# Six chunks made ahead instead of five, and a threshold search over six passes instead of five

### What does this kernel compute?

```python
def _L0_attn_ref(x, qkv_w, qkv_b, proj_w, proj_b, rel_bias):   # x: 2 x 4096 x 512
    xw = x.reshape(B, nW, W, D)                                # windows of 64 rows
    qkv = (xw @ qkv_w + qkv_b).reshape(B, nW, W, 3, H, hd)     # 16 heads of 32
    attn = jnp.einsum('bnqhd,bnkhd->bnhqk', q, k) * scale + _rel_pos_bias(rel_bias, W)[None, None]
    out = jnp.einsum('bnhqk,bnkhd->bnqhd', jax.nn.softmax(attn, axis=-1), v)
    return out.reshape(B, S, D) @ proj_w + proj_b

def _L0_ffn_ref(x, Wg, W1, W2, W3):                            # 8 experts, hidden size 1024
    scores = (x_flat @ Wg.T).T
    top_vals, token_idx = jax.lax.top_k(scores, capacity)      # capacity 1024 of 8192 rows
    token_w = jax.nn.softmax(top_vals, axis=-1)
    xg = x_flat[token_idx]
    h = jax.nn.silu(jnp.einsum('eic,ehc->eih', xg, W1)) * jnp.einsum('eic,ehc->eih', xg, W3)
    y = jnp.einsum('eih,ech->eic', h, W2) * token_w[..., None]
    return jnp.zeros_like(x_flat).at[token_idx.reshape(-1)].add(y.reshape(-1, c))

xn = _layernorm(x)
x = x + _L0_attn_ref(xn, ...) + _L0_ffn_ref(xn, ...)
```

### What does the change do?

FAR goes from 11 to 10 and LEAD from 7 to 9. Chunks 10 to 15 are made ahead instead of 11 to 15; they are loaded in passes 1 to 6 and turned and scored in passes 2 to 7, instead of passes 4 to 8 and 5 to 9. The search begins in pass 9 instead of pass 10. The slots, which were all of n = 1 to 5 in order, come from a list: three rounds in pass 9, four a pass (n = 2 to 5) in passes 10 to 12, the last in pass 13 at n = 2, where n = 4 and 5 stay with the room and the base. Slot n = 1 is used no more, and n = 3 not in pass 13. TensorE's wait for the scores ahead of a slot is left out where the slot holds no round.

```diff
-FAR = 11
-LEAD = 7
+FAR = 10
+LEAD = 9
 HUNT = FAR - 1
...
+        PLACES = [(HUNT, n) for n in (3, 4, 5)] + [(c, n) for c in range(HUNT + 1, NCH - 3) for n in (2, 3, 4, 5)]
+        PLACES += [(NCH - 3, n) for n in (2, 4, 5)]
+
         def slot(c, n):
 
-
-            return 5 * (c - HUNT) + n - 3
+            return PLACES.index((c, n)) if (c, n) in PLACES else -1
...
                 if c < HUNT or c == NCH - 1:
                     return
                 i = slot(c, n)
-                pe.wait_ge(s_ready, G * c + (0, 0, 0, 1, 2, 3)[n])
+                if i >= 0 or c == NCH - 2:
+                    pe.wait_ge(s_ready, G * c + (0, 0, 0, 1, 2, 3)[n])
                 if 1 <= i <= READ_BASE:
                     pe.wait_ge(bank_read, i)
```

### What did one profiled run look like?

How to read it: one execution, slowest core, us unless ns; L and a number is a source line. 1 busy time by engine, 2 the same in 40 slices (tenths; PEclk the granted TensorE clock), 3 DMA queues, 4 the chain that set the end, 5 groups by cost and what they waited for, 6 DMA issues and landing times.

```text
span 1985.7 us, 39569 instructions
## 1 busy us (share of the span) xinstructions
PE 1944.6 (98%) x16755; PEld 1573.3 (79%) x16755; DVE 1155.4 (58%) x1657; ACT 647.7 (33%) x953; POOL 594.8 (30%) x410
## 2 busy tenths in 40 slices
PE   8999999999999999999999999999999999999998
PEld 7778777777777777778788888888888888888886
DVE  7666778887678887767454345344543463435321
ACT  4333333333243442423333232332332323323321
POOL 2445544554444454542211220212012202121111
PEclk9999999999999999999999999999999999999999
DMA  7344455656533322234443343532433335324311
GB/s 202 109 130 130 131 170 173 164 159 183 131 102 86 86 81 78 68 102 142 108 133 86 80 107 89 127 80 59 135 85 78 103 93 127 79 59 137 64 22 22
DMA packets 170608, 213.61 MB, mean 108 GB/s; under 512 B 31712, under 2 KB 103776, under 8 KB 170464
## 3 DMA queue, kind: packets, MB, share of 16 engines
q1 hardware_dynamic: 143456, 152.82, 27.1%
q0 software_dynamic: 14336, 33.56, 9.6%
q10 hardware_dynamic: 12672, 25.17, 3.5%
HBM read 127.08 MB, written 51.38 MB: 90 GB/s over the span
## 4 chain that ended last, share of the span: by engine, by line
PE 51%; DVE 1%; SPq 1%; ACT 0%; issue 0%; DMA 0%; POOL 0%; POOLq 0%
PE ps_e L59 17%; PE ps_e L61 17%; PE ps_e L60 17%; SPq L199 1%; PE ps_e L159 1%; DMA raw<-in_w 0%; ACT w_hi L1772 0%; DVE xn L1893 0%; DVE w_lo L1887 0%; DVE hm L1919 0%; DVE xgt_lo L1898 0%; DVE x_f L147 0%; DVE hot_more L147 0%; DVE hot_v L137 0%; POOL out_rows L1736 0%
## 5 line engine op out<-in xcount | busy, mean ns | idle before, releaser
L59 PE MATMUL ps_e<-xgt_hi,w_hi 128*128 128x512 f32 x1024 | 401.0, 392 | 0.1
L60 PE MATMUL ps_e<-xgt_lo,w_hi 128*128 128x512 f32 x1024 | 398.4, 389 | 0.0
L61 PE MATMUL ps_e<-xgt_hi,w_lo 128*128 128x512 f32 x1024 | 398.3, 389 | 0.0
L1919 DVE TENSOR_TENSOR hm<-ps_e,silu 128x512 f32<-128x512 f32 x128 | 88.4, 691 | 453.3 <-PE ps_e L61 452.6
L1736 POOL DMA_INDIRECT out_rows<-x_res,idx x64 | 100.7, 1573 | 428.5 <-ACT x_res L1804 414.7
L61 PEld LDWEIGHTS ps_e<-xgt_hi,w_lo 128*128 128x128 f32 x1024 | 192.2, 188 | 40.2
L60 PEld LDWEIGHTS ps_e<-xgt_lo,w_hi 128*128 128x128 f32 x1024 | 192.3, 188 | 38.9
L59 PEld LDWEIGHTS ps_e<-xgt_hi,w_hi 128*128 128x128 f32 x1024 | 192.2, 188 | 39.0 <-DVE xgt_lo L1898 0.3
L188 POOL DMA_INDIRECT x_in<-xn_rows,idx x64 | 77.3, 1208 | 477.0 <-DVE idx L180 304.3
L59 PE MATMUL ps<-xt_hi,wqk_hi 128*128 128x512 f32 x512 | 208.0, 406 | 3.3 <-POOL xt_lo L540 1.6
L1792 ACT ACTIVATE h_hi<-hm 128x512 fp32r<-128x512 f32 x128 | 81.0, 632 | 382.6 <-DVE hm L1919 379.7
(11 more groups left out here) (199 smaller groups left out, 3398.8 us busy)
## 6 DMA issues: line engine op xcount, KB each, us to landing
x_f<-in_w SPq DMA_DIRECT2D x48, 512.0 KB
raw<-in_w SPq DMA_DIRECT2D x48, 512.0 KB
x_res<-in_x SPq DMA_DIRECT2D x16, 1024.0 KB, 5.6
xn<-x_in SPq DMA_DIRECT2D x256, 64.0 KB, 2.0
pt<-pn_sb SPq DMA_DIRECT2D x248, 64.0 KB
out_rows<-x_res ACTq DMA_DIRECT2D x15, 1024.0 KB, 4.2
xn_rows<-xt_plain SPq DMA_DIRECT2D x9, 1024.0 KB, 4.4
x_in<-xn_rows SPq DMA_DIRECT2D x28, 256.0 KB, 4.4
```

Source lines behind the costliest of these rows:

```text
L59: nc.tensor.matmul(out, w_hi, x_hi, start=start, stop=False)
L60: nc.tensor.matmul(out, w_hi, x_lo, start=False, stop=False)
L61: return nc.tensor.matmul(out, w_lo, x_hi, start=False, stop=stop)
L1919: v.tensor_tensor(hm[:, m % 2, :], ps[:, 2 * (m % 2) + 1, :], silu[:, m % 2, :], ALU.mult).then_inc(hm_ready, 1)
```

### How long did it take before?

| what | value |
|---|---|
| time, median of 3 runs | 1989.53 us (1983.64 to 1990.93) |
| time of the profiled execution | 1987.5 us |
| its span | 1985.7 us |
| TensorE (PE) busy | 1944.6 us, 98% |
| VectorE (DVE) busy | 1155.4 us, 58% |
| ScalarE (ACT) busy | 647.7 us, 33% |
| GpSimd (POOL) busy | 594.8 us, 30% |

### What happened to the run time?

Change in run time: -0.44%.

The kernel after takes 1979.53 us (median, 1978.15 to 1981.85) against 1987.2 us for the kernel before on the same chip; the ratio is 0.9956, with a 95% interval of 0.9942 to 0.997. The profiled execution of the kernel after has a span of 1976.4 us.

A forecast was written before the change was run, and what follows sets the result against it. The prediction took TensorE to set the pace, with its waiting during the search as what could be won. Terms of -2.3 - 1 - 1 + 0.5, some 4 us, gave 1986 us, between 1977 and 1994.

The forecast's parts named there:

- TensorE's waiting in the pass that ends the search goes, 2.3 us.: Between 720 and 770 us, TensorE's 2.3 us wait for ScalarE's copy of the keys was expected to go.
- About 1 us of smaller waits in the other search passes goes.: In the search, with one round fewer per full pass, about 1 us of TensorE's smaller waits was expected to go.
- The stall of the first search pass moves with it.: In the first search pass the stall stays but moves with the search, as the sum of terms and three rounds remain.
- Moving the made-ahead work and making one chunk more costs well under 1 us: Made-ahead work moved from passes 4-9 to 1-7, nearly hidden behind TensorE, one chunk more: 0.5 us added in the sum.
- The stretch from 478 to 530 us gives back about 1 us: That pass, with 2.9 us less busy time and clock 0.93, wins about 1 us by losing its made-ahead work.
- The rival: Two early passes, chunk 10 loading behind first rows' stores, each lose 2.9 us and 3.6 us of clock: 2001 us; slower, 0.10.

The follow-up runs named there:

- second trace: Trace from running the kernel before once more with no edit: 1986.25 us, ratio 0.9988 (0.9974 to 1.0003) to the comparison runs of the same kernel.

### Why was the prediction right in its outcome and wrong in its reason?

The forecast was a gain of some 4 us to 1986 us, within 0.5% of the kernel before, and a range of 1977 to 1994 us. Measured were 1979.53 us and a ratio of 0.9956 (0.9942 to 0.997): inside the range, with nearly double the gain, and for another cause than the one the sum was built on. That the range held is partly luck: with the search (2.6 us won) and the made-ahead work (some 2 us lost) as they were measured, and without the stretch that was misread, the forecast's sum is a gain of about half a microsecond.

**The main cause.** The kernel before stops TensorE inside bursts of short products because its next instructions have not come. (A pass is the attention block's work on one chunk of 512 rows, some 52 us. A burst is 32 short products, for one group of four heads: the products of probabilities and values, or the scores.) TensorE's program is fetched in 107 pieces, 1.75 MB in all or 16 KB a piece; the page of the kernel before has them as

```profile
q8 instruction: 107, 1.75, 0.4%
```

The products of probabilities and the scores that follow them are 256 records of weight loads and matmuls in the trace, as many as one piece holds (all 27,531 of TensorE's records, with the body of its one loop counted once, are 107.5 times 256), and TensorE is through them in 1.7 us. Where the end of a piece falls near the end of such a pair, and the DMA engines are full of a store of 1 MB or of other large transfers, the piece behind it comes too late: in the kernel before TensorE stood for 2.62 us at the start of pass 9, in both traces, and for 1.24 us in one and 0.39 us in the other in pass 7. With the smaller ones, 0.4 to 0.9 us each, that is 5.0 and 4.3 us in the two traces. TensorE went on 1.2 to 1.6 us after the packet with the next piece had come in. The change puts 51 more of TensorE's instruction records ahead of that burst of pass 7 and 34 ahead of that of pass 9 (as many as making the chunks early does alone), and has taken the made-ahead traffic out of pass 9; neither stop is in the profile after. Two runs show that the place in the program decides. The kernel before with 16 tiny products more in its first chunk, which move its instructions by 4096 bytes and change nothing else, lost both stops (one of 0.7 us came up elsewhere) and took 0.9976 (0.9965 to 0.9988) of the time. The kernel after with 19 such products, which put two ends of pieces back into such bursts, got stops of 2.90 and 1.37 us, at the two bursts that had been worked out ahead, and took 0.9992 (0.9981 to 1.0003). So of the gain of 0.44%, 0.24 to 0.36 points go with the place of the pieces; the tiny products themselves cost about 0.8 us (0.04%), which makes the first number a little small and the second a little large.

The Trainium skill, "Runtime: NRT & Kernel Launch", section "Instruction fetch mechanics", says that instructions come in blocks of 16 KiB, fetched ahead by a DMA queue of the sequencer's own, and that the cost of crossing a block is "mostly hidden". The traces agree on the blocks (107 of them for 1.75 MB) and on the rule, since most of the crossings show no wait; they do not agree where a block is a pair of short bursts amid full DMA engines, which cost up to 2.90 us.

**The clock.** The trace of the kernel before shows a granted clock of 0.93 in the stretch of pass 9, and half speed behind the stop, until about 514 us. In the traces of all runs such a stretch in the attention part stands directly behind an idle stretch of TensorE of 1.4 us or more, but for one, which stands behind the 2.07 us of tiny products. Not every such idle stretch brings one, and which ones do differs between executions of one kernel. The mean granted clock was 0.9943 in 31 runs of the kernel before and 0.9954 in 23 others, and 0.9965 in 6 runs of the kernel after. A straight line through the times and clocks of 64 runs of the kernel before gives about 1.5 us for each 0.001 of mean clock, so an estimated 2 to 3 us of the 7.7 are clock. At the clocks of its own runs the kernel after lies 5.5 us below that line, which is near what the traces add up to: 4.3 to 5.0 us of stops and 2.6 us of search, less some 2 us for the made-ahead work. That the better clock comes of having fewer stops is not shown: with two stops put back the kernel after still had 0.9963.

**Step by step.**

- *TensorE's waiting in the pass that ends the search goes, 2.3 us.* Right: 2.34 us became 0.59 us, and that pass went from 57.8 to 56.3 us. With three rounds put back into it, the wait of 2.3 us and the 57.8 us came back.
- *About 1 us of smaller waits in the other search passes goes.* Right: a pass with four rounds takes 53.1 us, one with five 54. With the term above, the whole search became about 2.6 us cheaper: its five passes take 272.0 us, or 220.9 us less one plain pass of 51.1 us, and its four passes in the kernel before (second trace) took 223.5 us. The forecast had 3.3 us for the two terms.
- *The stall of the first search pass moves with it.* Right: 2.39 us before, 2.35 us after.
- *Moving the made-ahead work and making one chunk more costs well under 1 us (0.5 in the sum).* This size was wrong. A pass that makes a chunk ahead takes 55 us and not 52. Passes 1 to 8 of the kernel after and one plain pass are 485.7 us, passes 1 to 9 of the kernel before without its stops (the run with moved instructions) 483.6 us: some 2 us, which eats most of what the search gains. Part of it stands as waits: from 60 to 510 us the kernel after has 3.5 us, in five pieces, in which TensorE waits for VectorE's low part of the attention output (ot_lo), and the second trace of the kernel before has 0.9 us, in two pieces, up to 560 us. The reading failed on the busy column of TensorE, 51.96 against 51.06 of 52 us, where pipelined products overlap and hide a slower pace. The column beside it had it: its weight loads were busy for 41.47 us in a plain stretch and 39.16 us in one with made-ahead work, a ratio of 1.06, and so are 55 and 52 us. The Trainium skill, "Perfetto Trace Analysis", section "Identifying the Most-Contended Engine", says that the busy time of matmuls is no good measure of how close TensorE is to its peak, because they are pipelined, and has the busy share of weight loads as one of two to use instead. The trace agrees: in the kernel after the weight loads took 41.48 us in a plain stretch and 39.27 and 40.55 us in two with made-ahead work.
- *The stretch from 478 to 530 us gives back about 1 us, as that pass loses its made-ahead work.* This is the step that failed. Right place, wrong cause, and far too small: the stop there was 2.62 us alone, and moving the instructions alone, which took it away with others, gave 0.24%, about 5 us. A stop in the middle of a burst, put down to nothing, was in the trace of the kernel before and was read as load.
- *The rival: two early passes, with chunk 10 loaded behind the stores of the first rows, stall as that stretch does, 2001 us.* It did not come: from 114 to 166 us TensorE was busy for 51.32 of 52 us at a clock of 1.00. Its terms, twice 2.9 and 3.6 us, on top of 1986 us make 1999 us. Two early passes did stall in the kernel after once its instructions were moved by 4864 bytes, by 1.37 and 2.90 us.

The early making of the chunks with the search left as it was took 0.9955 (0.9942 to 0.9968), as much as the whole change: the thinner search, the part from which the forecast had most of its gain, cannot be told from nothing in the plain times. That run had the better clock, 0.9975 on average; set against the line of the clock above it gains 3.2 us and the whole change 5.5 us, and the difference of 2.3 us fits the 2.6 us of the pass lengths. This is an estimate from runs of different sessions.

**What stays open.** What sets the moment at which a packet of instructions begins is not settled. The kernel after has ends of pieces a little earlier in such bursts (after 54 records and not 59 or 60) in passes 3 and 4 without a stop: there the packets had begun before TensorE entered the piece ahead of them, and the DMA engines were less full (0.20 of the time from 207 to 212 us, 0.54 from 272 to 277 us). And a burst at the place that stopped for 1.37 us under full DMA engines was held up by about 0.3 us where they were nearly idle (0.12 of the time). Traffic alone was not varied in any run.

### What carries over to other kernels?

A wait that the profile puts down to "issue", in the middle of a run of equal short products, is a sign that the engine may have no instructions: look for a packet on the instruction queue that ends shortly before the engine goes on (1.2 to 1.6 us here), and for full DMA engines in the same microseconds. An edit to an unrolled program of this size can move such stops in or out by chance, so a gain or loss of a few tenths of a per cent should be tested against the same kernel with a few idle instructions put in near its start before the edit gets the credit. For the pace of TensorE, compare its weight loads or the length of a pass and not the busy time of its products.

### What did the runs show of the hardware that was not expected?

- TensorE can run short of instructions in unrolled code: up to 2.90 us in one stop, with the DMA engines busy for most of that time. With the DMA engines busy for 0.12 of a stretch, a burst at the same place of a piece as one that had stopped for 1.37 us took 1.20 us instead of 0.9.
- Of 727 ends of pieces in eight traces, none was passed sooner than 1.2 us after the packet of the next piece. The packet began, at the median, 0.93 us after TensorE had entered the piece ahead, so most pieces came in only while TensorE worked through the one ahead of them.
- The loop of the expert block fetches nothing: from 1171.6 to 1865.0 us the kernel before has no packet on that queue, while TensorE goes round a body of 1324 instruction records, more than five pieces.
- The same kernel takes from 1980.3 to 1994.7 us with mean granted clocks from 0.999 to 0.991, and over 64 runs the times follow the clock closely (correlation -0.93): the clock that falls behind idle stretches of TensorE is the larger part of the spread between its executions.
